# Blocked keys by 64 rows, rounding on ScalarE, high channels by batch, and new stage orders in the tile loop of an audio tower

## The chip, the cores and the metric

The kernel runs on one core of a Trainium2 chip. The metric is the device time of one execution in microseconds (us). A core has five engines with a queue each, which run their instructions in program order and meet through semaphores: TensorE (PE, matmuls and transposes, writes to PSUM banks), VectorE (DVE), ScalarE (ACT), GpSimd (POOL) and SyncE (SP, which issues DMAs).

## What is computed

64 sequences of 125 steps and 192 channels go through five blocks. Cut to what matters here:

```python
# block t: depthwise convolution (7 taps), pointwise, relu, max over pairs of steps -> 62 steps
h = relu(w_pw @ (dwconv(x) + b_dw) + b_pw); h = max over pairs; h = layernorm(real(fft2(h))) * gamma + beta
# block a: attention with relative positions, 8 heads, keys of 64, values of 96
q = (x @ Wq) * 64**-0.5; content = (q + r_w_bias) @ k.T; rel = relative_shift((q + r_r_bias) @ r_k.T)
h = h + softmax(content + rel) @ v @ Wo + bo                     # x = layernorm(h)
# block f: gated feed-forward, activations rounded to 8 bits per token, ternary weights
xq = round(rmsnorm(x) * g * 127 / max|.|); up, gate = split(xq @ w_in); y = silu(gate) * up
h = h + bitlinear(y, w_out)                                      # rounds y in the same way
# block b: attention with rotary positions, 12 query heads of 16 on 3 key/value heads
h = h + softmax(rope(q) @ rope(k).T * scale) @ v @ Wo
# experts: each token goes to the best of 8 experts (silu(x @ w1) * (x @ w2)) @ w3
```

## The kernel before

The tile loop (blocks t, a, f, b and the router r) goes over 32 tiles of two sequences; a tile has 128 partitions, 64 for each sequence, 62 of them used. After the loop, which stores each token's row by expert, a second loop does the experts.

Every engine has one list of stages. `overlapped` runs body n of an engine as its list in order, and a stage with the number k in the list works on tile n - k. So one body holds stages of up to six tiles, and the order inside an engine's queue is that of the list; what depends on another engine waits on a semaphore. The lists were written out by hand. A stage is named by its block: `a_project` is the query and key projection of block a. `after_previous(engine, semaphore, count)` is a wait on the work of the tile before.

Names that matter below. PSUM banks: `pa0`, `pa1`, `pa2` belong to block a, `pf0` and `pf1` to f, `pb0` and `pb1` to b, `pt` to t. `a_project` (PE, line 618) writes queries to `pa0` and keys to `pa2`; it waits for `a_xTr` and, at line 620, for both copies of the previous tile's heads, which ACT's `a_copy_heads_hi` (reads `pa2`) and `a_copy_heads_lo` (reads `pa1`) count in the one semaphore `a_or`:

```python
pe.wait_ge(a_xTr, m + 1)
after_previous(pe, a_or, 2 * m)
```

`a_bias_q` (DVE, line 1176) makes `qr` and `qw`, the query with either bias. `a_relative` multiplies `qr` with the positions; ACT copies the result to `rel_tok`; SP writes it to `rel_scores` in DRAM and reads it back shifted by one column per row into `rel_skew` (lines 411 and 416); `a_max_scores` (DVE) adds it to the content scores. In block f, `f_silu` (DVE), `f_square_y` (ACT), `f_inv_sqrt_y` (POOL) and `f_quantise_y` (DVE, the function `quantise`) lead to the rounded `f_yq`, which PE transposes (`f_transpose_y`), ACT copies (`f_copy_y`) and PE multiplies (`f_down`); `f_residual` (DVE), `f_scale` (POOL) and `b_normalise_in` (ACT, line 965) follow. In block b, `b_key_blocks` (DVE, lines 1286 and 1288) spreads the transposed keys so that one matmul of `b_scores` does several heads: `kBD_lo` holds 8 heads on 128 rows, `kBD_hi` 4 heads on 64. In block t the 192 channels are 128 low and 64 high ones. Lines 556, 559 and 856 are helpers: every matmul, transpose and ACT copy has that line in the trace, so its tiles tell what it is.

Of the kernel before, what the change touches and what calls it, by code (L numbers as in the profile page):

```python
# [86 lines left out]
def audio_tower(nc, x, taps, w_pw, b_pw, dft, dft_seq, gamma, beta,  # L87
# [7 lines left out]
    with ctx:  # L95
# [16 lines left out]
        c_eps = sb("c_eps", [P, 5])  # L112
# [9 lines left out]
        c_dft = lp("c_dft", [P, KT, 2 * D])  # L122
# [8 lines left out]
        pooled = lp("pooled", [P, KT, 2, T])  # L131
        hT = lp("hT", [P, KT, 2, TP])
# [9 lines left out]
        c_bias_q = lp("c_bias_q", [P, 2, HP])  # L142
        rk = lp("rk", [P, HP, REL])
# [9 lines left out]
        rel_tok = lp("rel_tok", [P, 2, REL, HP])  # L153
        rel_skew = lp("rel_skew", [P, 2, T, HP])
# [38 lines left out]
        kBD_lo = lp("kBD_lo", [P, 2 * REP, P])  # L193
# [164 lines left out]
        def _(sp):  # L358
# [46 lines left out]
            def a_skew(m):  # L405
# [46 lines left out]
        def _(pool):  # L452
            for dst, value in ((half[:, :], -0.5), (c_eps[:, 0:1], EPS), (c_eps[:, 1:2], EPS_RMS), (c_eps[:, 2:3], 1.0 / D),
                               (c_eps[:, 3:4], 1.0 / HID0), (c_eps[:, 4:5], -1.0)):
                pool.memset(dst, value).then_inc(half_set, 1)
# [38 lines left out]
            def scale_and_shift(k):  # L494

                def stage(m):
# [4 lines left out]
                    pool.wait_ge(var_eps[k], 2 * m + 2)  # L501
                    pool.tensor_tensor(out=rstd[k][:, :], in0=var[k][:, :], in1=half[:, :],  # L502
                                       op=ALU.pow).then_inc(rstd_ready[k], 1)
                    pool.wait_ge(rstd_ready[k], m + 1)
# [13 lines left out]
            def r_scatter(m):  # L518
# [8 lines left out]
                (2, a_keep), (5, b_scale), (3, f_inv_sqrt_y), (1, t_inv_sqrt), (1, t_scale), (5, r_scatter),  # L527
                (3, f_scale), (2, a_scale), (2, f_inv_sqrt_x)))
# [1000 lines left out]
```

## Time and profile before

| | us |
|---|---|
| median of 3 runs | 1327.02 |
| lowest, highest | 1320.28, 1327.03 |
| profiled execution | 1325.19 |
| its span, first to last instruction | 1323.4 |

| engine | busy us in the span | share |
|---|---|---|
| PE | 1055.9 | 80% |
| DVE | 935.0 | 71% |
| ACT | 729.2 | 55% |
| POOL | 357.7 | 27% |

Set-up and the first tile take the first 55 us or so, the tile loop ends at 1083 and the experts take the rest. In the loop the share of each engine is nearly level, so the loop is read tile by tile, not as an average over the span. The chain that ended last is shared out as 48% "issue" and many small pieces, and names no single line; so who waits for whom, the windows of one tile and the order of the pieces are what is read.

### The profile page before, as it was taken

What the parts mean: (1) busy time and instruction counts of PE and PEld (TensorE: products, weight loads), DVE (VectorE), ACT (ScalarE), POOL (GpSimd) and SP (SyncE); (2) the same over time, 40 slices, a digit from 0 to 9 for tenths busy, and PEclk for the clock granted to TensorE, in tenths of its full rate; (3) what the DMA queues carried; (4) which work ended last, traced back from release to release, by engine and by line L of the source; (5) the groups of instructions that cost most, each with busy time, mean ns of one, the idle gap of its engine ahead of it and who ended that gap; (6) DMA issues with size and microseconds to landing.
All of it is one profiled execution on the core that took longest, in us unless ns stands there. A gap on an engine that the chain in (4) does not pass through costs nothing.

```text
span 1323.4 us, 30155 instructions
## 1 busy us (share of the span) xinstructions
PE 1055.9 (80%) x9022; PEld 817.9 (62%) x9055; DVE 935.0 (71%) x2986; ACT 729.2 (55%) x2417; POOL 357.7 (27%) x980
## 2 busy tenths in 40 slices
PE   2577888888888888888888888888886531888885
PEld 1455766666666666666666666666664321777774
DVE  2267888888888888888888888888886531455553
ACT  1336766766666666666666666666665310333331
POOL 2012233332222333323333222233332112122222
PEclk9779998999999999999999999999999655899998
DMA  8100011111111111111111111111110017111111
GB/s 285 36 30 30 30 42 35 35 50 39 43 36 35 35 35 35 35 41 35 35 35 50 41 42 35 35 35 35 35 36 30 7 53 204 44 53 51 51 53 38
DMA packets 47102, 64.03 MB, mean 48 GB/s; under 512 B 6557, under 2 KB 38080, under 8 KB 46944
## 3 DMA queue, kind: packets, MB, share of 16 engines
q1 hardware_dynamic: 41600, 47.99, 11.7%
q0 software_dynamic: 5472, 15.67, 3.7%
q8 instruction: 15, 0.25, 0.1%
q14 instruction: 15, 0.12, 0.0%
HBM read 36.57 MB, written 27.37 MB: 48 GB/s over the span
## 4 chain that ended last, share of the span: by engine, by line
issue 48%; DVE 18%; POOL 15%; PE 8%; ACT 4%; DMA 3%; SPq 2%; POOLq 1%; DVEq 0%; ACTq 0%
PE bank_a L556 3%; DMA w_hi<-in_w 2%; PE bank_b L556 2%; DVE f_gate L1216 1%; DVE conv_hi L1124 1%; DVE amax_y L1217 1%; POOL rstd_f L502 1%; DVE o L1198 1%; POOL rstd_b L502 1%; POOL rstd_t L475 1%; POOL rstd_a L502 1%; POOL hold_a L515 1%; POOL rstd_y L486 1%; DVE conv_lo L1120 1%; DVE res_b L1258 1%
## 5 line engine op out<-in xcount | busy, mean ns | idle before, releaser
L1120 DVE SCALAR_TENSOR_TENSOR conv_lo<-xT_lo,c_taps,conv_lo 128x248 f32<-128x248 f32 x192 | 90.2, 470 | 35.8 <-ACT conv_hi L890 26.2
L480 POOL TENSOR_TENSOR var_y<-ssq_y,c_eps 128x1 f32<-128x1 f32 x32 | 6.1, 190 | 346.4 <-ACT f_sq L987 346.4
L556 PE MATMUL bank_a<-e_xT,w_now 128*128 128x128 f32 x544 | 72.1, 288 | 23.3 <-DVE e_gate L1404 21.6
L1399 DVE COPY w_now<-w_sb 128x512 f32 x34 | 14.5, 427 | 107.5 <-PE bank_a L556 104.3
L556 PEld LDWEIGHTS bank_a<-e_xT,w_now 128*128 128x128 f32 x544 | 66.4, 199 | 32.7 <-DVE w_now L1400 29.3
L965 ACT ACTIVATE b_in<-res_b,norm_shift_f,rstd_f 128x192 f32<-128x192 f32 x32 | 17.5, 546 | 120.0 <-POOL norm_shift_f L505 120.0
L1016 ACT ACTIVATE p<-bank_b,max 128x62 f32<-128x62 f32 x384 | 80.6, 336 | 5.4 <-DVE max L1295 5.4
L1065 ACT ACTIVATE e_tanh<-bank_a 128x512 f32<-128x512 f32 x34 | 20.3, 597 | 110.4 <-PE bank_a L556 110.4
L556 PE MATMUL bank_a<-c_wv,a_xT 64*64 64x384 f32 (+1 forms) x512 | 78.7, 500 | 0.1
L556 PE MATMUL bank_a<-a_xT,c_wq 64*128 64x128 f32 (+1 forms) x512 | 75.0, 289 | 1.7 <-ACT a_xT L856 1.6
L1286 DVE TENSOR_TENSOR kBD_lo<-bank_b,c_blocks 128x1024 f32<-128x1024 f32 x32 | 39.2, 1224 | 50.3 <-PE bank_b L559 50.3
L556 PE MATMUL bank_a<-c_wo,oT 128*128 128x192 f32 x384 | 73.0, 341 | 1.9 <-ACT oT L856 1.9
L556 PE MATMUL bank_a<-rk,qr 64*128 64x123 f32 x512 | 56.8, 389 | 22.1 <-ACT kBD L856 18.0
L939 ACT ACTIVATE p<-s,max 128x62 f32<-128x62 f32 x256 | 64.1, 334 | 11.9 <-DVE max L1187 11.9
L556 PE MATMUL bank_a<-a_xT,c_wk 64*128 64x128 f32 (+1 forms) x512 | 69.8, 282 | 0.0
L556 PEld LDWEIGHTS bank_a<-a_xT,c_wq 64*128 64x128 f32 (+1 forms) x512 | 62.8, 191 | 10.8 <-ACT a_xT L856 2.8
L556 PEld LDWEIGHTS bank_a<-rk,qr 64*128 64x128 f32 x512 | 48.6, 279 | 30.4 <-ACT kBD L856 30.4
L1124 DVE SCALAR_TENSOR_TENSOR conv_hi<-xT_hi,c_taps,conv_hi 128x124 f32<-128x124 f32 x192 | 65.9, 343 | 0.0
L556 PEld LDWEIGHTS bank_a<-c_wo,oT 128*128 128x128 f32 x384 | 63.3, 194 | 3.9 <-ACT oT L856 2.6
L556 PEld LDWEIGHTS bank_a<-a_xT,c_wk 64*128 64x128 f32 (+1 forms) x512 | 63.0, 192 | 0.0
L856 ACT ACTIVATE f_xqT<-bank_f 128x128 bf16<-128x128 bf16 x64 | 13.8, 268 | 88.5 <-PE bank_f L559 88.5
L556 PE MATMUL bank_b<-c_wqkv,b_xT 128*128 128x288 f32 x128 | 60.8, 620 | 1.3 <-ACT b_xT L856 1.3
(259 smaller groups left out, 3127.6 us busy)
## 6 DMA issues: line engine op xcount, KB each, us to landing
rel_scores<-rel_tok SPq DMA_DIRECT2D x32, 492.0 KB, 2.6
rel_skew<-rel_scores SPq DMA_DIRECT2D x64, 124.0 KB, 2.8
x_tok<-in_x SPq DMA_DIRECT2D x32, 187.5 KB
w_sb<-in_w POOLq DMA_DIRECT2D x8, 512.0 KB, 6.1
e_rest<-routed SPq DMA_DIRECT2D x34, 97.0 KB
e_tok<-routed SPq DMA_DIRECT2D x34, 96.0 KB, 1.9
w_sb<-in_w SPq DMA_DIRECT2D x1, 3072.0 KB, 20.1
w_hi<-in_w POOLq DMA_DIRECT2D x8, 256.0 KB, 6.8
```

What stands on the lines that cost most here:

```text
L475: pool.tensor_tensor(out=rstd[k][:, :], in0=var[k][:, :], in1=half[:, :], op=ALU.pow).then_inc(rstd_ready[k], 1)
L502: pool.tensor_tensor(out=rstd[k][:, :], in0=var[k][:, :], in1=half[:, :], op=ALU.pow).then_inc(rstd_ready[k], 1)
L556: return nc.tensor.matmul(dst, lhsT, rhs, start=start, stop=stop)
L856: return nc.scalar.activation(dst, src, ACT.Copy)
L939: last = nc.scalar.activation(p0[:, h, 0:T], s0[:, h, :], ACT.Exp, bias=max0[:, h:h + 1])
L965: nc.scalar.activation(dst, src, ACT.Identity, scale=rstd[k][:, :], bias=shift[k][:, :]).then_inc(done, 1)
L1016: last = nc.scalar.activation(p1[:, h, 0:T], src[:, at * T:(at + 1) * T], ACT.Exp, bias=max1[:, h:h + 1])
L1065: nc.scalar.activation(e_tanh[:, :], pa0[:, :], ACT.Tanh, scale=0.5).then_inc(e_tanhr, 1)
L1120: c.mark(v.scalar_tensor_tensor(conv_lo[:, :, :], xT_lo[:, :, k:k + PAIRS], c_taps[:, 0, k:k + 1], conv_lo[:, :, :], ALU.mult, ALU.add))
L1124: ins = v.scalar_tensor_tensor(conv_hi[:, :], xT_hi[:, k:k + PAIRS], c_taps[:, 1, k:k + 1], conv_hi[:, :], ALU.mult, ALU.add)
L1286: v.tensor_tensor(kBD_lo[:, :, :], pb1[:, 0:P].unsqueeze(1).broadcast_to([P, 2 * REP, P]), c_blocks[:, :].unsqueeze(2).broadcast_to([P, 2 ...
L1399: v.tensor_copy(w1_now[:, :], weights_of(w1_sb, e)).then_inc(e_lo_set, 1)
```

## The change

It changes the tile loop only. Blocked keys: `kBD_lo` holds 4 heads twice, on rows 0 to 63 and 64 to 127, and `b_scores` does three groups of 4 heads with 64 rows each. `a_bias_q` on DVE makes `qr` alone; a new ACT stage `a_bias_qw` makes `qw` from it by adding `bias_step`, the difference of the biases. `quantise` is cut: DVE's `scale_of` ends with the scale, a new ACT stage `f_round` multiplies and adds the magic number and then takes it off, without the upper clamp, and a new POOL stage `dequantise` makes the factors to go back. The high channels of block t lie by batch on partition halves. `rel_tok` and `rel_skew` are laid out by head first, so that the scores are read in order, and the shifted read takes eight runs of 62 numbers per partition in place of two of 248. Several pairs of semaphores become one. `a_probs_transpose` to `a_copy_probs`, `f_gate` to `f_silu` and other neighbours are now split over two bodies, and the order of every list but SP's is new.

```diff
-        c_dft = lp("c_dft", [P, KT, 2 * D])
+        c_dft = lp("c_dft", [P, 3, 2 * D])
-        rel_tok = lp("rel_tok", [P, 2, REL, HP])
-        rel_skew = lp("rel_skew", [P, 2, T, HP])
+        rel_tok = lp("rel_tok", [P, 2, HP, REL])
+        rel_skew = lp("rel_skew", [P, 2, HP, T])
-        kBD_lo = lp("kBD_lo", [P, 2 * REP, P])
+        kBD_lo = lp("kBD_lo", [P, REP, P])
...
-                        rel_skew[TP * b:TP * b + TP, :, :, :].rearrange("p a s h -> p a (s h)"),
-                        bass.AP(rel_dram.tensor, b * TP * 2 * RW + (T - 1) * HP,
-                                [[2 * RW - HP, TP], [RW, 2], [1, T * HP]])).then_inc(a_rel, 16)
+                        rel_skew[TP * b:TP * b + TP, :, :, :].rearrange("p a h s -> p (a h) s"),
+                        bass.AP(rel_dram.tensor, b * TP * 2 * RW + T - 1,
+                                [[2 * RW - 1, TP], [REL, 2 * HP], [1, T]])).then_inc(a_rel, 16)
...
+            def dequantise(k, w):
+                def stage(m):
+                    pool.wait_ge(qsc_ready[k], m + 1)
+                    after_previous(pool, f_yr if k == "x" else f_yread, m)
+                    pool.tensor_tensor(out=dq[k][:, 0:1], in0=unit[k][:, :], in1=w, op=ALU.mult).then_inc(dq_ready[k], 1)
...
             overlapped(pool, (
-                (2, a_keep), (5, b_scale), (3, f_inv_sqrt_y), (1, t_inv_sqrt), (1, t_scale), (5, r_scatter),
-                (3, f_scale), (2, a_scale), (2, f_inv_sqrt_x)))
+                (4, f_dequant_y), (6, r_scatter), (4, f_scale), (3, a_scale), (5, b_scale), (3, f_inv_sqrt_x),
+                (3, f_dequant_x), (2, a_keep), (1, t_inv_sqrt), (1, t_scale), (3, f_inv_sqrt_y)))
...
             def t_pointwise(m):
...
+                hi = [pt[b * KB:(b + 1) * KB, 2 * PAIRS:3 * PAIRS] for b in range(2)]
+                for b in range(2):
+                    mm(hi[b], c_wpw[:, 0, P:D], conv_lo[:, b, :], stop=False)
+                for b in range(2):
+                    mm(hi[b], c_wpw[:, 1 + b, P:D], conv_hi[:, :], start=False).then_inc(t_pw, 1)
...
             def b_scores(m):
+                groups = ((pb0, 0, 0, kBD_lo, slice(0, KB)), (pb1, 0, 0, kBD_lo, slice(KB, P)), (pb0, REP * T, 1, kBD_hi, slice(0, KB)))
+                for g, (dst, at, kt, kbd, r) in enumerate(groups):
+                    for b in range(2):
+                        rows = slice(b * TP, (b + 1) * TP)
+                        last = mm(dst[rows, at:at + REP * T].rearrange("p (h s) -> p h s", h=REP), qT1[r, kt, rows],
+                                  kbd[r, :, b * TP:b * TP + T])
...
             overlapped(pe, (
-                (1, t_transpose), (5, b_probs_transpose), (3, a_transpose_heads), (5, b_values), (3, a_output),
-                (5, b_transpose_o), (4, f_transpose_y), (2, a_transpose), (5, b_output), (4, f_down), (2, a_project),
-                (4, b_transpose), (2, a_relative), (4, b_project), (1, t_pointwise), (2, a_project_v),
-                (3, f_transpose_x), (4, b_transpose_qk), (2, a_scores), (3, f_project_up), (5, r_transpose),
-                (3, f_project_gate), (1, t_dft), (5, r_route), (4, b_scores), (2, a_probs_transpose), (1, t_dft_seq),
-                (2, a_values), (5, r_rank)))
+                (1, t_transpose), (3, a_transpose_heads), (5, b_transpose_o), (2, a_project), (4, f_transpose_y),
+                (5, b_output), (4, f_down), (3, a_output), (2, a_relative), (4, b_transpose), (1, t_pointwise),
+                (4, b_project), (2, a_scores), (2, a_project_v), (4, b_transpose_qk), (1, t_dft), (5, r_transpose),
+                (3, f_transpose_x), (4, b_scores), (1, t_dft_seq), (5, r_route), (2, a_probs_transpose),
+                (3, f_project_up), (3, f_project_gate), (5, r_rank), (4, b_probs_transpose), (2, a_values),
+                (4, b_values), (1, a_transpose)))
...
+            def a_bias_qw(m):
+                act.wait_ge(a_qrr, m + 1)
+                after_previous(act, a_s, 2 * m)
+                for hp in range(HP):
+                    last = nc.scalar.activation(qw[:, hp, :], qr[:, hp, :], ACT.Identity, bias=bias_step[:, hp:hp + 1])
+                last.then_inc(a_qwr, 1)
...
+            def f_round(k, work, dst, done):
+                def stage(m):
+                    act.wait_ge(qsc_ready[k], m + 1)
+                    nc.scalar.activation(work, work, ACT.Identity, scale=qsc[k][:, 0:1], bias=magic[:, 0:1]).then_inc(rounded_of[k], 1)
+                    act.wait_ge(rounded_of[k], m + 1)
...
+                    nc.scalar.activation(dst, work, ACT.Identity, bias=magic[:, 1:2]).then_inc(done, 1)
...
             def f_tanh_gate(m):
                 act.wait_ge(f_gt, m + 1)
+                act.wait_ge(dq_ready["x"], 3 * m + 3)
...
             overlapped(act, (
-                (1, t_copy_x), (5, b_copy_probs), (3, a_copy_heads_hi), (3, a_copy_heads_lo), (1, t_middle_tap),
-                (2, a_normalise_in), (5, b_copy_o), (4, f_copy_y), (2, a_copy_x), (4, b_normalise_in), (2, a_copy_k),
-                (3, f_normalise_in), (4, b_copy_x), (3, f_square_x), (2, a_copy_rel_odd), (2, a_copy_rel_even),
-                (4, b_copy_v), (5, r_normalise_in), (3, f_copy_x), (1, t_relu), (2, a_copy_v0), (4, b_copy_q),
-                (5, r_copy_x), (3, f_tanh_gate), (2, a_copy_v1), (2, a_expo), (1, t_copy_z), (3, f_square_y),
-                (2, a_copy_probs), (4, b_expo), (5, r_expo), (5, r_keep)))
+                (3, a_copy_probs), (5, b_copy_probs), (2, a_normalise_in), (4, f_square_y), (2, a_copy_x),
+                (1, t_copy_x), (3, a_copy_heads_hi), (1, t_middle_tap), (5, b_copy_o), (4, f_round_y),
+                (3, a_copy_heads_lo), (4, f_copy_y), (2, a_copy_k), (2, a_bias_qw), (4, b_normalise_in),
+                (2, a_copy_rel_odd), (2, a_copy_rel_even), (4, b_copy_x), (3, f_normalise_in), (3, f_square_x),
+                (4, b_copy_v), (1, t_relu), (5, r_normalise_in), (2, a_copy_v1), (2, a_copy_v0), (3, f_round_x),
+                (4, b_copy_q), (5, r_keep), (5, r_copy_x), (3, f_copy_x), (1, t_copy_z), (2, a_expo), (4, b_expo),
+                (5, r_expo), (3, f_tanh_gate)))
...
-                for i, (dst, sig) in ((1, (qr, a_qrr)), (0, (qw, a_qwr))):
-                    v.scalar_tensor_tensor(dst[:, :, :], q, DK ** -0.5, c_bias_q[:, i, :].unsqueeze(2).broadcast_to([P, HP, P]),
-                                           ALU.mult, ALU.add).then_inc(sig, 1)
...
-            def quantise(c, m, k, src, gain, work, dst, done):
+            def scale_of(c, m, k, src, gain, work):
...
-                c.mark(v.tensor_scalar(work, work, qsc[k][:, 0:1], MAGIC, ALU.mult, ALU.add))
...
-                v.tensor_scalar(dst, work, MAGIC + 127, MAGIC, ALU.min, ALU.subtract).then_inc(done, 1)
+                v.reciprocal(qsc[k][:, 0:1], unit[k][:, :]).then_inc(qsc_ready[k], 1)
...
             overlapped(dve, (
-                (1, t_convolve_1), (5, b_residual), (4, f_residual), (3, a_residual), (2, a_bias_q),
-                (1, t_convolve_2), (3, f_quantise_x), (4, b_rotate), (1, t_pool), (4, b_key_blocks),
-                (2, a_max_scores), (3, f_silu), (5, r_choose), (4, b_max_scores), (5, r_choose_one), (1, t_moments),
-                (2, a_normalise), (1, t_norm), (3, f_quantise_y), (4, b_normalise), (5, r_slots)))
+                (4, f_silu), (3, a_normalise), (5, b_normalise), (4, f_quantise_y), (1, t_convolve_1), (2, a_bias_q),
+                (5, b_residual), (4, f_residual), (1, t_convolve_2), (3, a_residual), (1, t_pool), (4, b_rotate),
+                (3, f_quantise_x), (4, b_key_blocks), (2, a_max_scores), (4, b_max_scores), (1, t_moments),
+                (5, r_choose), (5, r_choose_one), (1, t_norm), (5, r_slots)))
```

## Rows read from the trace of the kernel before

**Rows 1.** Windows, one tile: window, us, busy us per engine, PEclk, DMA share, GB/s

```profile
620.70:651.40 30.70, 27.10 (x239) 20.58 (x239) 25.77 (x85) 20.50 (x71) 9.45 (x27) 0.94 0.11 37
```

**Rows 2.** Waits of DVE in ten tiles: us in total, times, longest

```profile
DVE kBD_lo L1286 <- PE bank_b L559: 18.8, 10, 1.9
```

**Rows 3.** Timeline, PE in one tile: start us, us, engine, line, operation

```profile
624.46 1.15 PE L556 MATMUL bank_a<-a_xT,c_wq 128*128 128x128 f32 x8
...
627.32 0.27 PE L556 MATMUL bank_a<-a_xT,c_wk 64*128 64x128 f32 x1
...
633.60 0.58 PE L556 MATMUL bank_t<-conv_lo,c_wpw 128*128 128x248 f32 x2
...
635.44 2.26 PE L556 MATMUL bank_a<-c_wv,a_xT 128*64 128x384 f32 x15
```

**Rows 4.** Windows: early in the loop; before and in the slow stretch

```profile
130.00:160.00 30.00, 26.51 (x248) 20.31 (x248) 26.50 (x84) 21.80 (x78) 8.13 (x26) 1.00 0.11 33
627.60:629.80 2.20, 0.44 (x2) 0.17 (x2) 2.15 (x7) 1.61 (x4) 1.71 (x6) 1.00 0.00 0
629.80:633.40 3.60, 3.59 (x20) 2.94 (x21) 2.29 (x6) 2.36 (x7) 1.95 (x7) 0.53 0.00 0
```

**Rows 5.** Timeline of SP: the first and the 31st of 32 writes

```profile
54.44 0.33 SPq L411 DMA_DIRECT2D rel_scores<-rel_tok  x1
...
969.63 0.35 SPq L411 DMA_DIRECT2D rel_scores<-rel_tok  x1
```

**Rows 6.** Groups by line, ten tiles: count, busy us, mean ns, idle before

```profile
L1286 DVE TENSOR_TENSOR kBD_lo<-bank_b,c_blocks 128x1024 f32<-128x1024 f32 x10 | 12.2, 1224 | 18.8 <-PE bank_b L559 18.8
L1184 DVE TENSOR_TENSOR s<-bank_a,rel_skew 128x496 f32<-128x496 f32 x10 | 10.5, 1050 | 0.0
L1176 DVE SCALAR_TENSOR_TENSOR qw<-bank_a,c_bias_q 128x512 f32<-128x512 f32 x10 | 6.8, 681 | 0.0
L1223 DVE TENSOR_SCALAR f_gate<-f_gate,qscale_y 128x512 f32<-128x512 f32 x10 | 4.9, 486 | 0.0
L1231 DVE TENSOR_SCALAR f_yq<-f_gate 128x512 bf16<-128x512 f32 x10 | 4.3, 426 | 0.3
L983 ACT ACTIVATE f_tanh<-bank_f,dequant_x 128x512 f32<-128x512 f32 x10 | 6.9, 687 | 0.0
```

**Rows 7.** Timeline, ACT in one tile: first and last pieces of its runs

```profile
613.76 0.62 ACT L987 ACTIVATE f_sq<-f_y 128x512 f32<-128x512 f32 x1
614.38 0.57 ACT L856 ACTIVATE pT<-bank_a 128x512 f32<-128x512 f32 x1
...
617.72 0.44 ACT L856 ACTIVATE xT_lo<-bank_t 128x250 f32<-128x250 f32 x1
...
620.52 0.91 ACT L890 ACTIVATE conv_hi<-bank_t,c_taps 64x124 f32<-64x124 f32 x2
...
622.80 0.43 ACT L856 ACTIVATE oT<-bank_b 128x128 f32<-128x128 f32 x2 [0.80 <-PE bank_b L559]
...
623.61 0.71 ACT L856 ACTIVATE a_xT<-bank_a 128x128 f32<-128x128 f32 x3
```

**Rows 8.** Timeline: from `f_residual` to `b_in`, and the convolution's second half

```profile
625.76 0.42 DVE L1258 SCALAR_TENSOR_TENSOR res_b<-bank_f,dequant_y,res_f 128x192 f32<-128x192 f32 x1
...
628.15 0.55 ACT L965 ACTIVATE b_in<-res_b,norm_shift_f,rstd_f 128x192 f32<-128x192 f32 x1 [3.83 <-POOL norm_shift_f L505]
...
629.03 0.47 DVE L1120 SCALAR_TENSOR_TENSOR conv_lo<-xT_lo,c_taps,conv_lo 128x248 f32<-128x248 f32 x1
...
630.71 0.34 DVE L1124 SCALAR_TENSOR_TENSOR conv_hi<-xT_hi,c_taps,conv_hi 128x124 f32<-128x124 f32 x1
```

**Rows 9.** DMA issues: count, KB each, median us to landing

```profile
rel_scores<-rel_tok SPq DMA_DIRECT2D x32, 492.0 KB, 2.6
rel_skew<-rel_scores SPq DMA_DIRECT2D x64, 124.0 KB, 2.8
...
ident<-in_ident_in SPq DMA_DIRECT2D x1, 64.0 KB, 1.8
```

More of the change, by code:

```diff
@@ L500, in stage @@
                                        op=ALU.mult).then_inc(var_eps[k], 1)
[L501 to L504, printed above, removed]
+                    pool.wait_ge(var_eps[k], 3 * m + 2)
+                    pool.tensor_tensor(out=rstd[k][:, :], in0=var[k][:, :], in1=half[:, :], op=ALU.pow).then_inc(var_eps[k], 1)
+                    pool.wait_ge(var_eps[k], 3 * m + 3)
                     pool.tensor_tensor(out=shift[k][:, :], in0=neg_mean[k][:, :], in1=rstd[k][:, :],
@@ L756, in b_scores @@
             def b_scores(m):
+                pe.wait_ge(cleared, 3)
                 pe.wait_ge(b_qTr, m + 1)
                 pe.wait_ge(b_kBDr, m + 1)
[L759 to L764 removed]
+                groups = ((pb0, 0, 0, kBD_lo, slice(0, KB)), (pb1, 0, 0, kBD_lo, slice(KB, P)), (pb0, REP * T, 1, kBD_hi, slice(0, KB)))
+                for g, (dst, at, kt, kbd, r) in enumerate(groups):
+                    for b in range(2):
+                        rows = slice(b * TP, (b + 1) * TP)
+                        last = mm(dst[rows, at:at + REP * T].rearrange("p (h s) -> p h s", h=REP), qT1[r, kt, rows],
+                                  kbd[r, :, b * TP:b * TP + T])
+                        if g:
+                            last.then_inc(b_s, 1)
             def b_probs_transpose(m):
@@ L974, in f_square_x @@
                 nc.scalar.activation(f_sq[:, 0:D], f_in[:, :], ACT.Square, accum_out=ssq["x"][:, :]).then_inc(var_ready["x"], 1)
+            def f_round(k, work, dst, done):
[3 more added lines that the diff above has]
+                    act.wait_ge(rounded_of[k], m + 1)
+                    if k == "x":
+                        after_previous(act, f_xpose, m)
+                    else:
+                        after_previous(act, f_ypose, m)
+                    nc.scalar.activation(dst, work, ACT.Identity, bias=magic[:, 1:2]).then_inc(done, 1)
+                return stage
+            f_round_x = f_round("x", f_x[:, :], f_xq[:, :], f_xqr)
+            f_round_y = f_round("y", f_gate[:, :], f_yq[:, :], f_yqr)
             def f_copy_x(m):
@@ L1014, in b_expo @@
                 for h in range(H1):
-                    src, at = (pb0, h) if h < 2 * REP else (pb1, h - 2 * REP)
-                    last = nc.scalar.activation(p1[:, h, 0:T], src[:, at * T:(at + 1) * T], ACT.Exp, bias=max1[:, h:h + 1])
+                    src, at = (pb1, h - REP) if REP <= h < 2 * REP else (pb0, h if h < REP else h - REP)
+                    mx = 2 * REP + at if src is pb1 else at
+                    last = nc.scalar.activation(p1[:, h, 0:T], src[:, at * T:(at + 1) * T], ACT.Exp, bias=max1[:, mx:mx + 1])
                 last.then_inc(b_exp, 1)
```

159 lines of the change are left out of this document (79 added, 80 removed).

## The prediction

> **What bounds the kernel now.** I read the mean of one steady tile first, then who waits for whom, then the order of the pieces. One tile of the loop takes 30.70 us, with TensorE (PE) busy 27.1, VectorE (DVE) 25.8, ScalarE (ACT) 20.5 and GpSimd 9.4 of it [rows 1]. No engine fills its turn: the loop is a ring of in-order queues. DVE waits 1.9 us per tile for the transposed keys of the second attention [rows 2], ACT 3.8 us for `norm_shift_f` [rows 8]. TensorE's clock is part of the ring: after `a_project` (ends 627.59 [rows 3]) PE is busy for 0.44 of 2.2 us, and over the next 3.6 us the granted clock averages 0.53, which is nearly all of it at the lower of the two levels (1.2 in place of 2.4 GHz); early in the loop the same order ran at 1.00 throughout [rows 4]. 3.6 us with 0.47 of the clock missing cost 1.7 us of a tile. Between the first and the 31st write of the relative scores lie 915.2 us, 30.5 per tile [rows 5]; that times 30 is the part that the change can move. Start and drain run the same stages of single tiles one behind the other, the experts are untouched, and I leave all three as they are.
>
> **The work that leaves and comes.** DVE loses, per tile: the step to `qw`, 0.7; half of the 1024-column product into `kBD_lo`, 0.6; the two rounding passes on 512 columns, 0.49 and 0.43, so 0.9; their 192-column twins and four one-column instructions, about 0.9 (an estimate: each of the twins lies between nothing and its 512-column form); about 0.1 of the second pooling (half its columns); and the strided read of `rel_skew` becomes contiguous, where 1.05 us for 496 columns can fall to that of another 512-column operation on two inputs, 0.68, so 0.4, bounds 0 and 0.4 [rows 6]. Together 3.6 us. PE loses about 0.8: `b_scores` goes from two passes of 496 and 248 columns to two of 248, since groups on different rows and columns can run beside each other, and the upper half of `t_pointwise` likewise; bounds 0 and 1.0, and the layout below needs it no closer. GpSimd gets four one-column operations; it is idle two thirds of a tile [rows 1], and they end 5 us before `f_tanh_gate` and `f_residual`, which now wait for them. `r_scatter` moves ahead of `f_scale` on GpSimd, but waits for a slot of the body before, which is there.
>
> ACT gains `f_round_y`, two 512-column passes that wait for each other. `f_tanh`, 512 columns with one per-partition operand, takes 0.69 [rows 6]; the first pass has two such operands, so 1.45 for both, bounds 1.2 and 1.7. `f_round_x` is 1.0: 0.55 like `b_in`, 192 columns with scale and bias [rows 8], and 0.45. `a_bias_qw` is four instructions on 128 columns, 1.0, bounds 0.7 and 1.6 (three copies of 64 to 128 rows took 0.71 [rows 7]). ACT's work goes from 20.5 to 23.9. The 512-column rounding took 0.9 on DVE [rows 6], so it became dearer by half. The Trainium skill, "ScalarE: Activation LUTs", section "Rules for kernel authors", puts additions and multiplications on VectorE and not on ScalarE. By that rule the move costs the tile 0.55 us and by DVE's share of the work alone it would give back 0.9; the rows side with the rule as far as the passes are longer there.
>
> So DVE is left with 22.2, ACT has 23.9 and PE 26.3 (24.6 without the slow stretch): by sums alone a tile could fall to about 26. The orders do not let it.
>
> **The step that decides.** `a_project` keeps its wait on `a_or` for 2m, both copies of the previous tile's heads (line 620). ACT used to make them right behind each other at the head of its body. Now the second one, `a_copy_heads_lo`, stands eleventh, behind `f_round_y`. I lay out one body from the moment ACT has finished `f_tanh_gate`, the last of the old one; small durations without a group are start-to-start distances in the timeline of the same tile.
> ACT: `a_copy_probs` and `f_square_y` 1.1 (613.76 to 614.95 [rows 7]); `b_copy_probs`, `t_copy_x`, both head copies and the middle tap 3.7, which ran back to back in that length (617.72 to 621.43 [rows 7]); `b_copy_o` and `a_copy_x` 1.0 [rows 7]; `a_normalise_in` 0.5; `f_round_y` 1.45; 0.3 of waiting for `a_transpose`. `a_copy_heads_lo` ends at 8.0.
> PE: `a_values`, `b_values`, `a_transpose`, `t_transpose`, `a_transpose_heads` and `b_transpose_o` follow ACT's first copies: `a_values` can go at 0.6 and takes 0.9, `a_normalise` on DVE 1.2, `a_transpose_heads` waits for that until 3.1 with `t_transpose` ahead of it, 0.8, `b_transpose_o` 0.4, end at 4.2. Then PE stands before `a_project` until 8.0: **3.8 us of wait in each tile**, with nothing to overtake it. Queued behind are `f_transpose_y`, `b_output`, `f_down`, `a_output` and `a_relative`; `a_bias_q` stands still on DVE.
> `a_project` takes 3.1 at full clock (624.46 to 627.59 [rows 3]), `f_transpose_y` 0.4 behind it. ACT's next stage, `f_copy_y`, needs that transpose: ACT waits 3.5.
>
> Four more waits of ACT follow in the same body. `b_normalise_in`: behind the transpose lie `f_copy_y` 0.6, `f_down` 0.5, `b_residual` 0.6 in its way on DVE, and 2.4 from `f_residual` to `b_in` (625.76 to 628.15 [rows 8]), 4.1 in all; ACT has 2.7 to do (`f_copy_y`, `a_copy_k`, `a_bias_qw`), so it waits 1.4. `f_normalise_in`: DVE does the second half of the convolution first, 2.0 (629.03 to 631.05 [rows 8]), then `a_residual` with its GpSimd step, 2.4 like the other; that is 3.05 behind `b_in`, and ACT has 1.9 to do, so 1.1. `a_copy_v1`: PE has `t_pointwise`, `b_project`, `a_scores` and `a_project_v` before it (the first and the last ran from 633.60 to 637.70 [rows 3], 4.1; two more of 1.0), ACT waits 0.8. `f_round_x` 0.3 for `f_quantise_x`. The sum: 23.9 of work, 0.3, 3.5, 1.4, 1.1, 0.8 and 0.3 of waits make 31.3, and DVE's last stage ends 0.1 behind ACT's: **31.4 us per tile at full clock**, against 30.7 now with the slow stretch in it. What DVE and PE save is hidden: both wait for `a_project` as well.
>
> Bounds: the unknown ACT prices move this by 0.6 down and 0.8 up.
>
> **The clock.** A PE that stands for 3.8 us unbroken does at least what lowered the clock behind 2.2 us that a small transpose broke [rows 4]. The work that then runs slow is `a_project`, in the ring with all of it. Nearest row: 1.7 lost in one slow stretch. Bounds 0 (the early tiles, clock 1.00) and 3.1 (all of `a_project` at half); I take 1.4, a bit less than the row, since part of the slow stretch can pass while PE still stands. That makes 32.8.
>
> **The skewed read.** The read of the relative scores goes from two runs of 992 bytes per partition to eight of 248. Write and read need 2.6 + 0.6 + 2.8 = 6.0 us now [rows 9]. In the new order the copies end at 17.2 and DVE wants the result at 24.6, so 1.4 us are free. If its time went by bytes it would cost nothing. If it went by runs above a fixed 1.8 (a load of 64 KB took that [rows 9]), the other 1.0 would be four times as long, the read 3.0 longer, and 1.6 of that would stand on the ring. I take nothing and keep 1.6 for the range. The Trainium skill, "DMA: Bandwidth & Descriptors", section "Why small descriptors are slow", speaks against this part: it counts 27% of overhead for a 256-byte descriptor. By that the read grows by at most 0.3 (an estimate from that page), inside the free time, and the sum stays; no row here has runs so short in bulk.
>
> **The sum.** 32.8 - 30.5 = 2.3 per tile; the first few tiles will run at full clock, so I count 62 us rather than 69 for 30 tiles. The profiled execution took 1325.2 (span 1323.4 and 1.8 around it): 1387. The median of the runs, 1327.0, lies 1.8 above that: 1388.
>
> **The rivals.**
> Full clock, the ring alone: 31.4 per tile, 30 x 0.9 = 27, so 1354. For it: clock 1.00 early in the loop. Against it: the longer idle time. 0.18.
> The read comes late as well: 34.4, 1.6 more per tile, 1388 + 48 = 1436. 0.12.
> **Faster**: the wait before `a_project` is not there or short, because ACT reaches `a_copy_heads_lo` when PE does. Place: that one wait. Without its 3.8 us, less 0.3 that comes back elsewhere, a tile takes 27.9 at full clock, 2.6 less than now, and the time is 1247. It decides from a wait of 2.9 us down, where a tile is back at 30.5. For it: DVE loses 3.6 of 25.8 us, and `f_round_y` would end just when an `a_project` begun at 4.2 ends, so the rest of the orders fit together. Against it: line 620 counts both copies, ACT is in order, and 7.7 us of its work stand before the second copy even if nothing waits. 0.14.
> No change: ACT's prices at their low ends and the clock kept, 30.5 to 30.8, 1325 to 1334. 0.08.
> The forecast itself, 1365 to 1415, has 0.48.
>
> **How the numbers follow.** Up to 1445 the late read is in; down to 1320 the case of no change is. Outside are the faster case and the worst of the late read with the clock, some 0.2 together. 0.5%, 6.6 us, is about what a measurement of this kernel tells from no change. Faster 0.14, same 0.08, slower 0.78.
>
> **What the profile of the changed kernel would show.** Right: the first `c_wq` matmul of each tile waits 3 to 4 us for ACT's `oT` from `bank_a`; DVE's `qr` waits about as long for PE; ACT's `f_yqT` waits 3 us or more for `bank_f`; ACT is busy 23 to 24.5 us in a tile of 31 to 34; DVE is busy about 22 and PE no more than now at full clock; the granted clock falls behind that wait. Wrong: a tile under 30 us; PE without a wait before `c_wq`; the granted clock at 1.00 in the whole loop (then the full-clock rival); DVE's `s` waiting for `rel_skew` (then the late read). If ACT is busy 26 us, my prices of the rounding were too low. If a tile takes 31.4 to 33.5 but PE waits elsewhere, the sum was right by accident.

## The result and the profile after

The changed kernel takes 1411.4 us (median of ten, 1407.3 to 1412.9) against 1320.3 (median of ten of before beside it): ratio 1.067, 95% interval 1.064 to 1.070 (the ratio on record is not the quotient of the two medians, 1.069, which lies in the same interval). It is slower, by some 23 us more than the forecast of 1388. The profiled execution took 1413.57 with a span of 1411.8; the one of before 1325.19.

In the changed kernel lines 578 and 581 are the helpers for matmuls and transposes and 882 the one for ACT's copies. From SP's timeline, the write of the relative scores at the start of three consecutive tiles:

```profile
521.91 0.34 SPq L416 DMA_DIRECT2D rel_scores<-rel_tok  x1
...
556.04 0.35 SPq L416 DMA_DIRECT2D rel_scores<-rel_tok  x1
...
590.17 0.34 SPq L416 DMA_DIRECT2D rel_scores<-rel_tok  x1
```

A tile takes 34.13 us, 30.70 before [rows 1]. The windows of one tile, and of four stretches in the tile before it (columns as in [rows 1]):

```profile
556.04:590.17 34.13, 27.53 (x248) 20.52 (x247) 22.17 (x75) 24.10 (x79) 10.11 (x32) 0.90 0.11 34
...
540.00:542.00 2.00, 0.01 (x1) 0.00 (x0) 1.80 (x5) 1.96 (x6) 0.25 (x1) 1.00 0.00 0
542.00:544.20 2.20, 0.03 (x1) 0.03 (x1) 1.72 (x6) 2.06 (x4) 1.55 (x3) 0.57 0.00 0
544.20:547.00 2.80, 2.80 (x13) 2.80 (x14) 0.00 (x0) 0.00 (x0) 0.00 (x0) 0.50 0.19 71
...
547.00:549.00 2.00, 2.00 (x15) 1.78 (x16) 0.00 (x0) 0.00 (x0) 0.00 (x0) 0.50 0.00 0
```

VectorE lost 3.6 us of work, ScalarE gained 3.6, and TensorE does nothing from 540.0 to 544.2. In the second half of that time the granted clock falls to 0.5 (1.2 GHz), and there it stays through 4.8 us of work. The waits in ten tiles (us in total, times, longest) name the cause:

```profile
DVE qr L1224 <- PE bank_a L578: 59.3, 10, 6.0
ACT f_yqT L882 <- PE bank_f L581: 58.1, 10, 5.9
...
PE bank_a L578 <- ACT oT L882: 41.8, 10, 4.3
```

The timeline of that stretch, by engines:

```profile
539.63 0.38 PE L581 MATMUL bank_b<-ident,o 128*128 128x128 f32 x2
...
542.07 0.81 ACT L1012 ACTIVATE f_gate<-f_gate,magic,qscale_y 128x512 f32<-128x512 f32 x1
...
542.91 0.72 ACT L1018 ACTIVATE f_yq<-f_gate,magic 128x512 bf16<-128x512 f32 x1
...
543.54 0.58 ACT L882 ACTIVATE oT<-bank_a 128x512 f32<-128x512 f32 x1
...
544.17 2.07 PE L578 MATMUL bank_a<-a_xT,c_wq 128*128 128x128 f32 x8 [4.16 <-ACT oT L882]
546.04 1.91 PE L578 MATMUL bank_a<-a_xT,c_wk 128*128 128x128 f32 x8
...
549.34 0.27 PE L578 MATMUL bank_a<-a_xT,c_wq 64*128 64x128 f32 x1
...
549.70 0.69 DVE L1224 SCALAR_TENSOR_TENSOR qr<-bank_a,c_bias_q 128x512 f32<-128x512 f32 x1 [5.98 <-PE bank_a L578]
...
549.99 0.60 ACT L882 ACTIVATE f_yqT<-bank_f 128x512 bf16<-128x512 bf16 x1 [5.87 <-PE bank_f L581]
```

`oT` with 512 columns is the second head copy. It follows the two passes of `f_round_y`; `a_project` starts with its end and takes 5.4 us where it took 3.1 [rows 3], its first eight matmuls 2.07 in place of 1.15. ScalarE and VectorE both stand until it is over.

**Where the 88.4 us between the two profiled executions lie.** From the first to the 31st write 1019.6 us against 915.2 [rows 5]: +104.4, or 33.98 per tile against 30.51. From the 31st to the 32nd +5.3. The first write came 5.9 earlier. From the last write to the last routed row 84.7 and 84.8. From there on, in the experts, that no line of the change touches, 225.5 against 240.8: -15.3. Since this last part has two speeds for a reason that stays open (see the end), the experiments are read by the mean tile between the first and the 31st write, beside the time.

### The profile page after: what moved, and what is told of

The parts are those of the page before. It is cut to its first block, busy times and chain, and to the rows that moved or that the text cites. A ratio compares the mean times of both kernels' runs of the same rounds, so it can differ in the third digit from the quotient of the medians.

```text
span 1411.8 us, 30996 instructions
## 1 busy us (share of the span) xinstructions
PE 1073.8 (76%) x9278; PEld 821.5 (58%) x9311; DVE 822.9 (58%) x2699; ACT 846.3 (60%) x2673; POOL 377.6 (27%) x1111
## 4 chain that ended last, share of the span: by engine, by line
issue 34%; PE 23%; DVE 16%; ACT 10%; POOL 10%; DMA 6%; POOLq 1%; SPq 1%; DVEq 0%; ACTq 0%
PE bank_a L578 9%; PE bank_t L578 5%; PE bank_b L578 5%; PE bank_b L581 2%; DMA rel_skew<-rel_scores 2%; POOL routed L546 2%; DMA w_hi<-in_w 2%; ACT p L1065 2%; DVE max L1337 2%; ACT p L971 2%; DVE f_gate L1265 2%; POOL rstd_f L508 2%; DVE f_y L1286 1%; ACT f_sq L1035 1%; DVE amax_y L1266 1%
## 5 line engine op out<-in xcount | busy, mean ns | idle before, releaser
L578 PE MATMUL bank_a<-a_xT,c_wq 64*128 64x128 f32 (+1 forms) x512 | 119.8, 405 | 128.2 <-ACT oT L882 128.2
L578 PEld LDWEIGHTS bank_a<-a_xT,c_wq 64*128 64x128 f32 (+1 forms) x512 | 104.3, 302 | 143.9 <-ACT oT L882 115.9
L1224 DVE SCALAR_TENSOR_TENSOR qr<-bank_a,c_bias_q 128x512 f32<-128x512 f32 x32 | 22.1, 692 | 183.5 <-PE bank_a L578 183.5
L882 ACT ACTIVATE f_yqT<-bank_f 128x512 bf16<-128x512 bf16 x32 | 19.1, 597 | 176.1 <-PE bank_f L581 176.1
L578 PE MATMUL bank_a<-a_xT,c_wk 64*128 64x128 f32 (+1 forms) x512 | 113.2, 396 | 0.0
L578 PEld LDWEIGHTS bank_a<-a_xT,c_wk 64*128 64x128 f32 (+1 forms) x512 | 106.2, 305 | 0.0
L578 PE MATMUL bank_t<-c_dft,hT 128*64 128x384 f32 (+1 forms) x192 | 53.2, 517 | 1.4 <-ACT hT L923 1.4
L882 ACT ACTIVATE v<-bank_a 128x384 f32<-128x384 f32 x64 | 27.9, 488 | 41.4 <-PE bank_a L578 41.4
L578 PE MATMUL bank_b<-w_sb,e_y 128*128 x272 | 50.0, 327 | 2.0 <-DVE e_row L1461 2.0
L882 ACT ACTIVATE e_xT<-bank_t 64x128 f32<-64x128 f32 (+1 forms) x102 | 23.8, 268 | 41.8 <-PE bank_t L581 39.0
```

Of the source, the lines that this page charges most:

```text
L578: return nc.tensor.matmul(dst, lhsT, rhs, start=start, stop=stop)
L882: return nc.scalar.activation(dst, src, ACT.Copy)
L1224: v.scalar_tensor_tensor(qr[:, :, :], pa0[:, :].rearrange("p (h t) -> p h t", h=HP), DK ** -0.5, c_bias_q[:, 1, :].unsqueeze(2).broadcast_ ...
```

## The experiments

| kernel | time, us | ratio to before, 95% | mean tile, us |
|---|---|---|---|
| before (profiled) | 1325.2 | | 30.51 |
| after (profiled) | 1413.6 | 1.067 [1.064, 1.070] | 33.98 |
| copy early | 1252.4 | 0.948 [0.946, 0.950] | 28.80 |
| wait for one copy | 1236.7 | 0.936 [0.933, 0.939] | 28.29 |
| filled wait | 1347.3 | 1.019 [1.017, 1.022] | 31.87 |
| new operations, old orders | 1322.7 | 0.999 [0.996, 1.001] | 30.89 |
| old operations, new orders, one copy | 1302.5 | 0.985 [0.980, 0.991] | 30.33 |
| one copy, rounding on VectorE | 1239.0 | 0.938 [0.934, 0.943] | 28.43 |
| before, filled gap | 1286.1 | 0.973 [0.967, 0.979] | 29.19 |
| one copy, tanh first | 1311.6 | 0.994 [0.991, 0.998] | 30.56 |
| one copy, two swaps | 1235.5 | 0.937 [0.932, 0.941] | 28.25 |
| one copy, keys on 128 rows | 1244.9 | 0.943 [0.939, 0.948] | 28.53 |
| one copy, bias step on VectorE | 1235.7 | 0.933 [0.930, 0.936] | 28.24 |
| one copy, old skew layout | 1236.5 | 0.934 [0.931, 0.938] | 28.40 |

My theory was that of the prediction: `a_project` stands for the late second copy, and the clock falls behind it. The first rival: the work moved to ScalarE is too much, wherever it stands. The second: the new orders are bad as a whole.

**Copy early.** ScalarE's list alone:

```diff
-(3, a_copy_heads_hi), (1, t_middle_tap), (5, b_copy_o), (4, f_round_y), (3, a_copy_heads_lo),
+(3, a_copy_heads_hi), (3, a_copy_heads_lo), (1, t_middle_tap), (5, b_copy_o), (4, f_round_y),
```

> The changed kernel with one stage moved in ScalarE's list: the second head copy stands again right behind the first, ahead of the middle tap and of f_round_y. My theory (a_project stands for that copy, and the clock falls because TensorE stands): TensorE's wait before the first c_wq goes from 4.2 us to about 0.9, a_project from 5.4 back to about 3.1 us, ScalarE's f_yqT wait from 5.9 to about 0.5; a tile takes 28.3 to 29 us in place of 34.1 and the time is 1235 to 1265, below the kernel before. Rival one (ScalarE has become the bound through the rounding and the bias step): the waits move to other places, the tile stays over 31 and the time over 1330. Rival two (the new orders as a whole are at fault): the tile falls by less than 2 us, the time stays above 1350.

Measured: a tile of 28.8, 1252 us, TensorE's wait 0.9, the clock at 1.00 from 500 to 800. One stage moved by three places takes 5.2 us off each tile and makes the kernel faster than before by 5%. Both rivals fall.

**Wait for one copy.** `a_project` writes `pa0` and `pa2`; the second copy reads `pa1`. In the order of ScalarE's list the first copy is always counted first, so one less is enough:

```diff
-after_previous(pe, a_or, 2 * m)
+after_previous(pe, a_or, 2 * m - 1)
```

> The changed kernel with its orders as they are; only a_project's wait is for the first head copy alone, the one that reads a bank that a_project writes (2m-1 in place of 2m). My theory: the late second copy then holds up nothing; a_project begins about 0.4 us after b_transpose_o, f_yqT waits under 0.5 us, a tile takes 27.9 to 28.6 us, the time is 1225 to 1250. If the place of the copy in the list costs something else as well (a_output, ScalarE's own order), this kernel stays behind the one with the copy moved by 1 us per tile or more, 30 us in all. Rivals one and two: the tile stays over 31, the time over 1330.

Its timeline:

```profile
546.41 0.38 PE L581 MATMUL bank_b<-ident,o 128*128 128x128 f32 x2
...
547.30 1.16 PE L578 MATMUL bank_a<-a_xT,c_wq 128*128 128x128 f32 x8 [0.51 <-ACT oT L882]
...
548.98 0.81 ACT L1012 ACTIVATE f_gate<-f_gate,magic,qscale_y 128x512 f32<-128x512 f32 x1
```

The projection starts 1.7 us ahead of `f_round_y`, not behind it; 28.3 us per tile and 1237 us. The late place of the copy was harmless but for a wait that did not need it. It is the version to keep.

**Filled wait.** On the changed kernel, in front of `a_project`:

```diff
+pe.wait_ge(f_yr, m + 1)
+for i in range(6):
+    mm(pf1[:, 0:2 * D], ident[:, :], c_dft[:, 0, :])
```

> The changed kernel, wait and orders as they are, with work for nothing put in TensorE's standing time: six matmuls of 128x384 on the identity into a bank that is free then, right ahead of a_project. It measures the clock by itself. My theory: the granted clock stays at 1.00, a_project takes 3.1 us in place of 5.4, and the wait for the copy stays where it ends: a tile takes 31.4 to 31.9, the time is 1335 to 1350. If the clock falls for another reason than the standing (or the longer a_project has another cause), tile and time stay at 34.1 and 1413, or grow by the added work.

```profile
542.12 4.04 PE L578 MATMUL bank_f<-c_dft,ident 128*128 128x384 f32 x12
546.47 1.16 PE L578 MATMUL bank_a<-a_xT,c_wq 128*128 128x128 f32 x8 [0.32 <-ACT oT L887]
547.47 1.06 PE L578 MATMUL bank_a<-a_xT,c_wk 128*128 128x128 f32 x8
```

The projection still starts when the copy ends, but at full clock: a steady tile takes 31.84. So the clock alone costs 34.13 - 31.84 = 2.3 us per tile, and the ring at full clock is 31.84. The wait by itself costs 31.84 - 28.29 = 3.5.

**New operations, old orders.** All lists of before, with the new stages put where their work was (`f_round_y` behind `t_middle_tap`, `a_bias_qw` behind `a_copy_k`).

> All operations of the changed kernel in the orders of the kernel before on all engines; the new stages stand where their work was or was needed (f_round_y behind the middle tap, f_round_x ahead of f_copy_x, a_bias_qw behind a_copy_k, the dequantising steps on GpSimd behind the scale they need). It parts the operations from the orders. My theory: VectorE's 3.6 us and TensorE's 0.8 are worth something in any order, ScalarE has 10 us free: a tile takes 29 to 30.5, the time is 1270 to 1320. Rival (the operations are too dear on ScalarE, whatever the order): slower than the kernel before, over 1335.

My expectation was too good: the time is that of before, and by the mean tile, 30.89, it is 0.4 slower; the experts, 18 us shorter than in the profiled execution of before, hide that. Its tiles are of unequal length, from 29.7 to 32.6 us behind the second. SP's writes show it:

```profile
520.43 0.35 SPq L416 DMA_DIRECT2D rel_scores<-rel_tok  x1
...
551.57 0.34 SPq L416 DMA_DIRECT2D rel_scores<-rel_tok  x1
...
584.13 0.35 SPq L416 DMA_DIRECT2D rel_scores<-rel_tok  x1
...
614.08 0.34 SPq L416 DMA_DIRECT2D rel_scores<-rel_tok  x1
```

These three take 31.14, 32.56 and 29.95 us; the mean granted clock is 0.96 between 500 and 800. VectorE is busy 3.2 us less per tile than in [rows 1] (219.14 of 300 us), and a tile is no shorter: the time saved became waits.

**Old operations, new orders.** Old and new operations in old and new orders make four kernels; this is the fourth: the file of before with the lists of after and the one-copy wait.

> The fourth corner of a square: the operations of the kernel before (rounding and bias step on VectorE, 128-row key blocks, old layouts) in the changed kernel's orders, with a_project waiting for the first head copy alone. The others measured: old operations in old orders 1323, new operations in old orders 1323, new operations in new orders with that wait 1237. If the orders alone carry the gain, this one is at 1235 to 1255. If orders and operations need each other (the new orders stand on VectorE's freed 3.6 us of a tile: it is busy 25.8 with the old operations, and the key chain b_rotate to b_scores is 1.2 us longer), a tile takes 29 to 30 in place of 28.3 and the time is 1258 to 1290. If the operations are what the orders were made possible by, it is at 1315 or more.

30.33 per tile, between my second and third case: without the operations the new orders are worth 0.2 us per tile (30.33 against 30.51), with them 2.6 (28.29 against 30.89). Each half needs the other. Part of these differences is the clock, 0.94 and 0.96 from 500 to 800 in the old orders and 1.00 in the new ones; the kernel before at 1.00 comes below.

**Which operation is it?** Four parts undone one at a time, on the kernel with the one-copy wait. The rounding, at the end of `scale_of`, and out of ScalarE's list:

```diff
+dve.wait_ge(qsc_ready[k], m + 1)
+c.link(v.tensor_scalar(work, work, qsc[k][:, 0:1], MAGIC, ALU.mult, ALU.add))
+v.tensor_scalar(dst, work, MAGIC + 127, MAGIC, ALU.min, ALU.subtract).then_inc(done, 1)
...
-(4, f_round_y),
...
-(3, f_round_x),
```

> The kernel with the one-copy wait, and the rounding passes of both layers back on VectorE (two instructions each, right behind the reciprocal); all else as it was. ScalarE loses 2.5 us per tile (24.1 busy before), VectorE gains about 1.7 (22.0 before), and f_yq is ready about 1.2 us earlier. The Trainium skill's rule (ScalarE: Activation LUTs, Rules for kernel authors) says that this is the better place: by it the tile falls from 28.3 to 27 to 28 and the time to 1200 to 1230. If the placement does not matter because neither engine sets the turn, 1230 to 1242. If VectorE's longer head of the body (t_convolve_1, a_bias_q stand 0.9 later) sets the turn, 1245 to 1265.

The key blocks, with `b_scores`, `b_key_blocks`, `b_max_scores`, `b_expo` and `c_blocks` as before:

```diff
-kBD_lo = lp("kBD_lo", [P, REP, P])
+kBD_lo = lp("kBD_lo", [P, 2 * REP, P])
```

> One part undone alone: the kernel with the one-copy wait, but the blocked keys of the second attention on 128 rows and eight blocks as in the kernel before (1024 columns on VectorE, 1.22 us in place of 0.69; b_scores in passes of 496 and 248 columns, about 0.6 us longer). In the prediction I said that what VectorE and TensorE save is hidden behind the wait for the head copy. With that wait gone: if the key chain (b_rotate, the transposes, kBD_lo, b_scores, the maximum, b_expo) is on the ring, a tile takes 29.2 to 29.6 in place of 28.3 and the time is 1262 to 1277; if it is not, 1233 to 1245.

The bias step, in `a_bias_q` and out of ScalarE's list:

```diff
+for i, (dst, sig) in ((1, (qr, a_qrr)), (0, (qw, a_qwr))):
...
-(2, a_bias_qw),
```

> One part undone alone, on the kernel with the one-copy wait: qw is made by VectorE again, right behind qr (0.68 us there, 1.28 us of four instructions on ScalarE go). Undoing the rounding alone cost 0.2 us per tile and undoing the key blocks alone 0.36, yet all old operations together cost 2.1. If the bias step carries the rest (VectorE does qw just ahead of b_residual and f_residual, whose result b_in waits for), a tile takes 28.8 to 29.3 and the time is 1252 to 1268. If it too is hidden when alone, 1233 to 1246, and the parts cost only together.

The layout of the relative scores, with `rel_tok`, `a_relative`, the copies and the read as before:

```diff
-rel_skew = lp("rel_skew", [P, 2, HP, T])
+rel_skew = lp("rel_skew", [P, 2, T, HP])
```

> One part undone alone, on the kernel with the one-copy wait: the relative scores keep the old layout (heads innermost), so the skewed read has two runs of 992 bytes per partition in place of eight of 248, and VectorE's s reads with a stride (1.05 us in place of 0.66). VectorE waits 0.7 us for that read in this kernel, so the read is on the path here. If runs of 248 bytes cost next to nothing (3.1 us to landing in place of 2.8), the old layout loses 0.1 to 0.4 us per tile by the strided read: 1238 to 1250. If the short runs cost more than they seem, the old layout is the faster one: under 1232.

Mean tiles of 28.43, 28.53, 28.24 and 28.40 against 28.29: +0.14, +0.24, -0.05 and +0.11, 0.44 in all, where all old operations together cost 2.04. By the tile length that recurs most in the loop (28.52, 28.66, 28.29 and 28.48 against 28.29, and 30.42) it is 0.8 of 2.1. The waits of the kernel with the bias step on VectorE show how one part vanishes:

```profile
ACT b_in L998 <- POOL norm_shift_f L510: 27.9, 10, 3.0
```

ScalarE does 1.28 us less and waits 2.8 us for this step in place of 1.45. That each part alone finds slack of that kind, and that together they use it up, is argued from this one wait and not shown: the pooling on fewer columns, the GpSimd steps, and pairs of parts were not tried.

**Before, filled gap.** Matmuls on the identity ahead of `b_transpose` and behind it, in the kernel before:

```diff
-(2, a_project), (4, b_transpose), (2, a_relative),
+(2, a_project), (4, fill_1), (4, b_transpose), (4, fill_2), (2, a_relative),
```

> The kernel before with work for nothing in TensorE's idle 2.2 us behind a_project (1.0 us of matmuls on the identity ahead of b_transpose, 0.45 behind it, into a bank that is free then). My reading of the profile of before was that this idle time lowers the clock for 3.6 us and that this costs 1.7 us per tile. Right: the granted clock in the loop is 1.00, a tile takes 29.0 to 29.5 in place of 30.7 and the time is 1270 to 1290. Wrong (the clock falls for another reason, or the ring does not pass through the slow work): 1318 to 1335.

The two pieces are longer in the trace than the 1.0 and 0.45 us that I planned, 1.24 and 0.60, so 1.8:

```profile
606.40 1.24 PE L556 MATMUL bank_f<-c_dft,ident 128*128 128x384 f32 x4
...
607.89 0.60 PE L556 MATMUL bank_f<-c_dft,ident 128*128 128x256 f32 x2
```

29.10 us for a steady tile in place of 30.70, 1.6 less, and 1286 us. Windows from 500 to 800:

```profile
500.00:800.00 300.00, 278.41 (x2509) 208.26 (x2516) 265.43 (x863) 213.03 (x733) 96.19 (x275) 1.00 0.12 39
```

Work for nothing makes the kernel before 2.7% faster, since the granted clock now stays at 1.00 where [rows 4] has 0.53. By the mean tile it is 29.19. So at a clock of 1.00 the old operations in the new orders (30.33) are 1.1 us slower than in the old ones, and the change with the one-copy wait (28.29) is 0.9 ahead of the kernel before, not 2.2: more than half of what it gains per tile can be had by filling the gap alone.

**Two attempts at more.** Both on the one-copy wait, orders alone. Tanh first, in the lists of ScalarE, TensorE and VectorE:

```diff
-(3, a_copy_probs), (5, b_copy_probs), (2, a_normalise_in), (4, f_square_y),
+(4, f_square_y), (3, a_copy_probs), (5, b_copy_probs), (2, a_normalise_in),
...
-(2, a_expo), (4, b_expo), (5, r_expo), (3, f_tanh_gate)
+(2, a_expo), (3, f_tanh_gate), (4, b_expo), (5, r_expo)
...
-(5, r_route), (2, a_probs_transpose), (3, f_project_up), (3, f_project_gate),
+(5, r_route), (3, f_project_up), (3, f_project_gate), (2, a_probs_transpose),
...
-(4, f_silu), (3, a_normalise),
+(3, a_normalise),
...
-(1, t_norm), (5, r_slots)
+(1, t_norm), (3, f_silu), (5, r_slots)
```

> An attempt at a faster kernel on top of the one-copy wait, orders alone: f_project_up and f_project_gate go ahead of a_probs_transpose, where TensorE stands 1.15 us for p; f_tanh_gate goes ahead of b_expo (2.5 us) on ScalarE; f_silu goes from the head of VectorE's next body to behind t_norm; f_square_y goes to the head of ScalarE's body. If the ring of a tile runs from f_tanh through f_silu, the scale, the rounding, f_down, b_in, the keys and b_scores back to b_expo and f_tanh, about 1 to 2.5 us of it go: a tile takes 26 to 27.3 in place of 28.3, the time is 1165 to 1210. If another ring is as long (a_expo, the heads, a_normalise), 1225 to 1240.

2.3 us per tile lost, not gained:

```profile
547.83 1.31 PE L581 MATMUL bank_b<-ident,p 128*128 128x128 f32 x6 [1.51 <-ACT p L1065]
548.02 0.63 ACT L1035 ACTIVATE f_sq<-f_y 128x512 f32<-128x512 f32 x1
...
548.65 0.58 ACT L882 ACTIVATE pT<-bank_a 128x512 f32<-128x512 f32 x1
...
549.33 1.57 PE L578 MATMUL bank_a<-v,pT 64*64 64x97 f32 x32 [0.19 <-issue]
```

`b_expo` starts 3.0 us behind the start of `a_expo`, where it is 1.9 with the one-copy wait alone: 0.4 of waiting and the 0.7 of `f_tanh_gate` stand ahead of it. And `f_square_y` stands ahead of the copy that `a_values` needs; TensorE is busy for 1.5 us of 3 and the granted clock behind it is 0.58 (549 to 552). I had asked only what becomes earlier, not what becomes later. Two swaps, on VectorE and on TensorE:

```diff
-(5, b_residual), (4, f_residual),
+(4, f_residual), (5, b_residual),
...
-(2, a_scores), (2, a_project_v),
+(2, a_project_v), (2, a_scores),
```

> A second attempt at a faster kernel on top of the one-copy wait, two swaps of neighbours: f_residual ahead of b_residual on VectorE (b_in on ScalarE stands 1.45 us for its GpSimd step, and VectorE does 0.9 us of b_residual just ahead of it), and a_project_v ahead of a_scores on TensorE (ScalarE stands 1.24 us for v, while the scores are wanted 4 us after they are made). If both waits lie on the ring, 0.4 us each: a tile takes 27.4 to 27.9 in place of 28.3, the time is 1210 to 1226. If they are filled by other waits behind them, 1230 to 1242.

(In this kernel `b_residual` adds the next tile's `res_b`, which `f_residual` has just written; it computes something else with instructions of the same kinds and sizes, so only its time and its waits are read here.) The time didn't move. Its waits in ten or eleven tiles:

```profile
ACT f_in L997 <- POOL norm_shift_a L510: 17.2, 11, 1.6
...
ACT b_in L997 <- POOL norm_shift_f L510: 6.4, 10, 0.6
...
ACT v L882 <- PE bank_a L578: 2.3, 11, 0.2
```

`b_in` 1.45 to 0.6, `v` 1.24 to 0.2, and `f_in` from 0.5 to 1.6, with 0.4 more for `qscale_x`: the second case. 

## Why the prediction was right, and what was mis-sized

**The work.** By the groups of ten tiles, with each form by itself:

```profile
L941 ACT ACTIVATE qw<-qr,bias_step 128x128 f32<-128x128 f32 x40 | 12.8, 390 | 0.2
...
L1012 ACT ACTIVATE f_gate<-f_gate,magic,qscale_y 128x512 f32<-128x512 f32 x10 | 8.1, 814 | 0.3
...
L1018 ACT ACTIVATE f_yq<-f_gate,magic 128x512 bf16<-128x512 f32 x10 | 7.2, 722 | 0.3
...
L1328 DVE TENSOR_TENSOR kBD_lo<-bank_b,c_blocks 128x512 f32<-128x512 f32 x10 | 6.9, 692 | 2.4 <-PE bank_b L581 2.4
...
L1233 DVE TENSOR_TENSOR s<-bank_a,rel_skew 128x496 f32<-128x496 f32 x10 | 6.6, 662 | 1.2 <-DMA rel_skew<-rel_scores 1.2
...
L1012 ACT ACTIVATE f_x<-f_x,magic,qscale_x 128x192 f32<-128x192 f32 x10 | 5.5, 547 | 0.0
...
L1018 ACT ACTIVATE f_xq<-f_x,magic 128x192 bf16<-128x192 f32 x10 | 4.5, 455 | 0.3
```

`f_round_y` 1.54 (I took 1.45), `f_round_x` 1.00 (1.0), `a_bias_qw` 1.28 (1.0, bounds 0.7 and 1.6), `s` 0.66 (0.68). VectorE is busy 22.2 per tile (22.2 forecast), ScalarE 24.1 (23.9). TensorE saves less than the 0.8 I gave it: at full clock it is busy 25.6 with the old operations (252.38 of 300 us, tiles of 30.42) and 25.2 with the new (267.22, 28.29), so 0.4, within 0 and 1.0.

**The step that decides** held: the wait of 4.16 (3.8), the end of the copy 8.4 behind `f_tanh_gate` (8.0, of pieces that I had rounded down; as the rows have them, 1.19, 3.71 and 1.14, with the other three they make 8.3), ScalarE's other waits together about what I had (4.15 for all but `f_yqT`, from 34.13 - 24.11 - 5.87; I had 3.9), though not one by one: `f_in` waits 0.5 where I said 1.1, `v` 1.24 where I said 0.8. The ring at full clock is 31.84 by the filled wait; I had 31.4. The counterpart, 27.9 per tile and 1247 without the wait, was measured at 28.3 to 28.8 and 1237 to 1252.

**The clock was the mis-sized term**: 1.4 taken, 2.3 measured, within 0 and 3.1. I argued that part of the slow stretch would pass while TensorE still stands. It does (0.57 from 542.0 to 544.2), but 4.8 us of work run at 0.50 behind it, where [rows 4] had 3.6 at 0.53. Half of 4.8 is 2.4, about the 2.3 that the filled wait gave back: the longer standing was followed by the longer slow stretch. I should have gone above the nearest row, not below it. The row itself was read rightly: 1.7 us per tile in the kernel before, 1.6 by filling its gap.

**The first tiles**, which I took to run at full clock (62 us and not 69), did not: the granted clock is 0.89 from 130 to 160, where [rows 4] has 1.00.

**Start, drain and experts as they are** was wrong by 16 us in the changed kernel's favour (5.9 and 15.3 less, 5.3 more), which hid part of the larger loop: 104 us where I had 62, 88 in the end. That was luck: with these 16 us the time would have been 1427, still in the range up to 1445, but outside the 1365 to 1415 that I called the forecast itself.

**The skewed read** cost nothing, as taken:

```profile
rel_skew<-rel_scores SPq DMA_DIRECT2D x64, 124.0 KB, 3.1
```

0.3 above [rows 9], which agrees with the estimate of at most 0.3 that went by the Trainium skill, "DMA: Bandwidth & Descriptors", section "Why small descriptors are slow". VectorE waits 1.2 us for it in ten tiles. The rival by which the read would be 3.0 longer is out. On the kernel with the one-copy wait, VectorE waits 0.7 for it in two tiles of ten (my expectation spoke as if it were each); the old layout there is 0.1 per tile slower.

**The rounding on ScalarE** is dearer there (1.54 against 0.9 [rows 6]), yet placing it on either engine makes 0.14 us per tile of difference, 1239 and 1237: the rule of the Trainium skill that I weighed ("ScalarE: Activation LUTs", section "Rules for kernel authors") is right about the length and decides nothing, since neither engine's sum sets the turn.

So the "faster" rival failed on the one point that it named, a wait under 2.9 us, and the rest of it held nearly: with 0.5 us of wait a tile takes 28.3 us (27.9) and the change is 6.4% faster than before.

## What to carry to other kernels

When a hand-written order moves a stage back, look for every wait that counts it, and ask of each whether it needs that stage: here one count less in one wait turned 6.7% slower into 6.4% faster. Price a standing TensorE with the work that runs slow behind it as well as with its own length, and put work for nothing in its place to measure the two apart. Parts that cost little when undone alone can cost much when undone together (0.4 and 2.0 us per tile here), so orders and operations have to be judged as a pair.

## What the runs showed of the hardware

Matmuls that compute nothing pay: 1.8 us of them gave back 1.6 us of each tile in the kernel before, 4.0 us of them 2.3 in the changed one.

The experts' loop, the same code everywhere, has two speeds per round, 5.5 and 4.9 us: the kernel before runs the rounds at its end at 5.5 (241 us from the last routed row on, 237 with its gap filled), the changed kernel mostly at 4.9 (225.5; 222 to 226 in the other eleven kernels of the experiments). In the slower one TensorE stands 0.7 us for `e_gate`:

```profile
1194.43 2.02 PE L556 MATMUL bank_a<-e_xT,w_now 128*128 128x128 f32 x16 [0.71 <-DVE e_gate L1404]
```

and in the changed kernel it doesn't:

```profile
1291.41 2.02 PE L578 MATMUL bank_a<-e_xT,w_now 128*128 128x128 f32 x16
```

What chooses between them is open. It is worth 15 us, more than 1% of either kernel's time. The traces at 5.5 are the two with the operations and the orders of before together; with either of them new it is mostly 4.9, though the code of this loop is untouched. With one trace of each kernel that doesn't show whether the change does it.
